# Routing and scattering tokens on 128 partitions instead of 98 in a fused attention, recurrence and expert kernel

**Profile.** The page is one execution under the profiler, slowest core; times in us unless marked ns, Lnnn a source line. Parts: engine busy times, 40 slices in busy tenths (PEclk is TensorE's granted clock), DMA queues, the critical chain, the costliest instruction groups (busy, mean ns, idle before and its releaser), DMA issues.

```text
span 4411.6 us, 92805 instructions
## 1 busy us (share of the span) xinstructions
PE 3892.0 (88%) x29823; PEld 2528.1 (57%) x29823; DVE 2886.9 (65%) x7300; ACT 2357.6 (53%) x4519; POOL 2694.3 (61%) x3113
## 2 busy tenths in 40 slices
PE   4999999999999999999999999993199999999996
PEld 3665756657566575665766757661155555555553
DVE  4664756647566476665766647663188888888885
ACT  2454554544545545455454554541076666666664
POOL 3464556546655466654666646654477777777777
PEclk9999999999999999999999999996599999999998
DMA  4111211112111121111211212110122222222221
GB/s 103 28 33 28 58 36 38 40 30 58 36 37 40 31 57 36 37 42 33 53 37 36 47 30 51 37 36 13 37 78 76 76 76 77 75 78 75 76 67 29
DMA packets 499016, 216.25 MB, mean 49 GB/s; under 512 B 370756, under 2 KB 472633, under 8 KB 498539
## 3 DMA queue, kind: packets, MB, share of 16 engines
q1 hardware_dynamic: 434794, 157.05, 15.0%
q0 software_dynamic: 63744, 53.26, 4.2%
HBM read 91.70 MB, written 89.99 MB: 41 GB/s over the span
## 4 chain that ended last, share of the span: by engine, by line
PE 46%; DVE 18%; DMA 13%; issue 10%; ACT 6%; POOL 4%; SPq 2%; POOLq 1%; DVEq 0%; ACTq 0%
DMA out_y<-orow,ids 11%; PE banks L1548 5%; PE banks L1579 4%; PE banks L1561 3%; PE banks L1625 3%; PE banks L1611 3%; DVE weighed L1461 3%; POOL out_y L778 2%; PE banks L1533 2%; PE banks L1589 2%; PE banks L1614 2%; DVE xrow L1450 2%; PE banks L1527 2%; PE banks L1641 2%; DVE mx L1093 2%
## 5 line engine op out<-in xcount | busy, mean ns | idle before, releaser
L717 POOL DMA_INDIRECT rows_scratch<-rows,pos_u x1096 | 1079.6, 985 | 781.2 <-issue 658.6
L778 POOL DMA_INDIRECT out_y<-orow,ids x896 | 928.8, 1037 | 328.1 <-issue 299.5
L990 ACT ACTIVATE g<-banks,bst 128x512 f32<-128x512 f32 x896 | 566.1, 685 | 161.5 <-PE banks L1895 161.3
L822 ACT ACTIVATE probs<-probs 128x392 f32<-128x392 f32 x512 | 273.1, 536 | 640.5 <-DVE probs L1097 624.6
L686 POOL TENSOR_SCALAR k_heads<-k_sb,const 128x392 f32<-128x392 f32 x516 | 323.9, 641 | 411.9 <-issue 326.3
L1895 PE MATMUL banks<-xs,wst 128*128 128x512 f32 x1792 | 468.1, 403 | 41.7 <-issue 36.0
L1548 PE MATMUL banks<-k_heads,q_diag 128*128 128x196 f32 x2048 | 460.4, 348 | 18.8 <-issue 16.6
L1906 PE MATMUL banks<-g,w2st 128*64 128x512 f32 x1792 | 433.9, 605 | 0.0
L1895 PEld LDWEIGHTS banks<-xs,wst 128*128 128x128 f32 x1792 | 320.0, 188 | 139.0 <-issue 76.3
L697 POOL TENSOR_SCALAR v_heads<-v_tok,const 128x256 f32<-128x256 f32 x516 | 281.1, 566 | 175.8 <-DVE v_tok L1086 160.0
L1548 PEld LDWEIGHTS banks<-k_heads,q_diag 128*128 128x128 f32 x2048 | 326.2, 190 | 39.7 <-issue 21.3
(11 more groups left out here) (236 smaller groups left out, 7284.1 us busy)
## 6 DMA issues: line engine op xcount, KB each, us to landing
v_all<-v_tok SPq DMA_DIRECT2D x1032, 32.0 KB
rl<-rows_scratch SPq DMA_DIRECT2D x224, 136.0 KB
w2st<-in_W2pair SPq DMA_DIRECT2D x224, 128.0 KB
x_in<-in_x SPq DMA_DIRECT2D x272, 98.0 KB
rows_scratch<-pad SPq DMA_DIRECT2D x16, 1632.0 KB, 8.0
rows_scratch<-rows,pos_u POOLq DMA_INDIRECT x1096, 2.2
out_y<-orow,ids POOLq DMA_INDIRECT x896
rows_scratch<-pad SPq DMA_DIRECT2D x1, 4352.0 KB, 17.1
```

Source lines behind the costliest of these rows:

```text
L717: nc.gpsimd.indirect_dma_start(rows_dram, bass.IndirectOffsetOnAxis(ap=pos_u[:, col:col + 1], axis=0), rows[:, col, :], None, bounds_check ...
L778: nc.gpsimd.indirect_dma_start(out_rows, bass.IndirectOffsetOnAxis(ap=ids[:, k % 4, r:r + 1], axis=0), orow[:, k % 4, r, :], None, bounds_ ...
L990: nc.scalar.activation(g[:, k % 2, j, :], bank(j), ACT.Gelu, bias=bst[:, k % 2, j % 2, j // 2:j // 2 + 1]).then_inc(g_done.h, 1)
```

**Old kernel.**

| | before |
|---|---|
| time, median of 3 runs (range) | 4411.06 us (4407.73 to 4418.74) |
| the profiled execution: its own time, its span | 4413.42 us, 4411.6 us |
| granted TensorE clock, mean over the span | 0.957 |
| TensorE busy | 3892.0 us, 88% |
| VectorE busy | 2886.9 us, 65% |
| GpSimd busy | 2694.3 us, 61% |
| ScalarE busy | 2357.6 us, 53% |
| GpSimd, the 1,096 indirect DMAs of the scatter (L717) | 1079.6 us, 985 ns each |

**Computes.**

```python
def _L0_conv_ref(x, ...):        # attention in 7x7 windows, 4 heads, plus depthwise 3x3, 5x5, 7x7 convolutions
    attn = softmax(einsum('bnqd,bnkd->bnqk', q, k) * HD ** (-0.5))
    x_spa = einsum('bnqk,bnkd->bnqd', attn, v)
    xw = BETA * 0.25 * (x_spa + c3 + c5 + c7) + shortcut2
    y = silu(xo @ ffn_in_w.T) @ ffn_out_w.T
    xo = THETA * y + xo
    return (xo - mu) / sqrt(var + EPS) * ln_g + ln_b             # first norm

def _L1_attn_ref(x_in, ...):     # 32 steps, one per image, over all positions
    h_new = tanh(x_in[t] @ W_ih.T + b_ih + b_hh + h @ W_hh.T)

def _L1_ffn_ref(x, ...):
    top_p, top_idx = top_k(softmax(xt @ Wr + br), 2)             # two of eight experts per token
    weights = top_p / top_p.sum(-1)
    y_e = gelu((norm(xt) * ln_g[e] + ln_b[e]) @ W1[e] + b1[e]) @ W2[e] + b2[e]
    return sum of weights * y_e over the two experts

x = _L0_conv_ref(x)
t = tokens(x)
t = t + _L1_attn_ref(_ln_t(t))   # _ln_t: the second norm
t = t + _L1_ffn_ref(_ln_t(t))    # its norm: the third; the expert part norms once more
```

**Change tried.** Tokens are now laid out on 128 partitions, in 25 blocks of 128 columns (the last has 64) across the chunk borders, so that a round has 50 columns to route and to scatter instead of 64. The rows are turned in 7 groups of four blocks instead of 8 chunks. The pieces for the placing of the tokens (two for each entry of `PICKS`) are 8 instead of 10. The third norm and the logits work in 7 pieces of up to 512 columns instead of 8 of 392; the third norm's variances are summed into 32 rows of one bank with one product a piece instead of two products on the halves of a bank. 22 columns are scattered late, 28 early.

```diff
-NG = 2 * UNITS
+PT = 128
+BLOCKS_T = -(-CHUNKS * CW // PT)
+NG = 2 * BLOCKS_T
+RG = -(-BLOCKS_T // 4)
+REST = CHUNKS * CW - (BLOCKS_T - 1) * PT
+QN = -(-NG // 4)
-PICKS = ((0, 13), (13, 26), (26, 39), (39, 52), (52, 64))
+PICKS = ((0, 13), (13, 26), (26, 39), (39, 50))
-LATE = 36
+LATE = 28
+def wide_of(g):
+    return min(4 * PT, CHUNKS * CW - 4 * PT * g)
+def last_chunk(g):
+    return (4 * PT * g + wide_of(g) - 1) // CW
+def in_group(g):
+    return min(8, NG - 8 * g)
+def late_by(c):
+    return min(4 * c, NG - LATE)
...
         def put_rows(c, n):
-            col = column_of(c, n)
-            nc.gpsimd.indirect_dma_start(rows_dram, bass.IndirectOffsetOnAxis(ap=pos_u[:, col:col + 1], axis=0),
-                                         rows[:, col, :], None, bounds_check=NBLOCKS * BLOCK - 1,
+            col = 8 * c + n
+            held = slice(0, PT if col // 2 < BLOCKS_T - 1 else REST)
+            nc.gpsimd.indirect_dma_start(rows_dram, bass.IndirectOffsetOnAxis(ap=pos_u[held, col:col + 1], axis=0),
+                                         rows[held, col, :], None, bounds_check=NBLOCKS * BLOCK - 1,
...
-                    scatter(i - 1, LATE + 4 * (c - 1), LATE + 4 * c)
+                    if late_by(c) > late_by(c - 1):
+                        scatter(i - 1, LATE + late_by(c - 1), LATE + late_by(c))
...
         def deviations(i, n, c):
+            if n == 2:
+                nc.scalar.activation(sq_wide[:, c % 2, 0:wide_of(c)], bank(c % 2)[:, 0:wide_of(c)], ACT.Square
+                                     ).then_inc(sq_done[2].h, 1)
+                return
...
-            nc.vector.tensor_tensor(lg[:], bank(5)[0:ROWS2].rearrange("p (n e) -> p n e", e=E),
-                                    r_small[0:ROWS2, 9, :].unsqueeze(2).broadcast_to(wide), ALU.mult
+            for q in range(4):
+                nc.vector.tensor_tensor(lg[:, 0:whole].rearrange("p (g q j) e -> p g q j e", q=4, j=2)[:, :, q],
+                                        turned[:, 0:RG - 1, q], ...)
+            nc.vector.tensor_tensor(lg[:, whole:NG], turned[:, RG - 1, 0],
+                                    r_small[:, 9, whole:NG].unsqueeze(2).broadcast_to([PT, 2, E]), ALU.mult
...
             elif n == 16:
-                ins = v.tensor_scalar(row(14), row(14), valid[:, 0:1], valid[:, 1:2], ALU.mult, ALU.add)
+                for held, cols in ((slice(0, PT), slice(0, NG - 2)), (slice(0, REST), slice(NG - 2, NG))):
+                    part = r_small[held, 14, cols]
+                    v.tensor_scalar(part, part, valid[held, 0:1], valid[held, 1:2], ALU.mult, ALU.add)
+                ins = v.memset(r_small[REST:PT, 14, NG - 2:NG], -1.0)
...
+        def third_variance(i, g):
+            pe.wait_ge(sq_done[2].h, sq_done[2].upto(i, g + 1))
+            if g == 0:
+                pe.wait_ge(sd_done[1].h, sd_done[1].upto(i, GRP))
+            lo = 2 * (RG - 1 - g)
+            mm(bank(2)[0:32, 0:wide_of(g)], piece_rows[:, lo:lo + 32], sq_wide[:, g % 2, 0:wide_of(g)],
+               start=(g == 0), stop=(g == RG - 1)).then_inc(var_mm[2].h, 1)
...
         def logits(i):
-            for c in range(CHUNKS):
-                lo, p = 16 * (3 - c // 2), 64 * (c % 2)
-                last = mm(bank(4)[p:p + 64, 0:CW], wr_rows[:, lo:lo + 64], t2[:, c * CW:c * CW + CW],
-                          start=(c < 2), stop=(c >= CHUNKS - 2))
+            for g in sorted(range(RG), key=lambda g: (g % 4, g)):
+                lo, p = 16 * (3 - g % 4), 64 * (g // 4)
+                last = mm(bank(4)[p:p + 64, 0:wide_of(g)], wr_rows[:, lo:lo + 64], t2[:, 4 * PT * g:4 * PT * g + wide_of(g)],
+                          start=(g % 4 == 0), stop=(g in (3, RG - 1)))
...
         def turn_variances(i):
-            for piece in range(2):
-                for grp in range(GRP):
-                    lo = (GRP * piece + grp) * 128
-                    last = nc.tensor.transpose(bank(4)[0:ROWS2, lo:lo + 128],
-                                               var_rows[:, grp, ROWS2 * piece:ROWS2 * piece + ROWS2], ident)
+            for q in range(4):
+                last = nc.tensor.transpose(bank(4)[:, 32 * q:32 * q + 32], var_rows[:, PT * q:PT * q + PT], ident[0:32, 0:32])
...
         def turn_rows(i, c, projecting=True):
-            for q in range(4):
-                last = nc.tensor.transpose(bank(1)[0:ROWS2, 128 * q:128 * q + 128],
-                                           t2[:, c * CW + ROWS2 * q:c * CW + ROWS2 * q + ROWS2], ident)
+            for q in range(in_group(c) // 2):
+                lo, wide = PT * (4 * c + q), PT if 4 * c + q < BLOCKS_T - 1 else REST
+                last = nc.tensor.transpose(bank(1)[0:wide, 128 * q:128 * q + 128], t2[:, lo:lo + wide], ident)
...
-                if 3 <= k < CHUNKS + 3:
-                    centred(i, 2, k - 3)
-                if k >= 4:
-                    variance(i, 2, k - 4)
+                for g in range(RG):
+                    if last_chunk(g) + 3 == k:
+                        centred(i, 2, g)
+                for g in range(RG):
+                    if last_chunk(g) + 4 == k:
+                        third_variance(i, g)
```

More of the change, by code:

```diff
@@ L77 @@
 K_HALF = K_PAIR + 3
-CONSTS = K_HALF + 2
+K_PIECE = K_HALF + 2
+CONSTS = K_PIECE + 32 + 2 * RG - 2
 S_BACK = 0
 S_RANK = S_BACK + 128 * 2 * GC
-S_ONE = S_RANK + ROWS2
-S_OWN = S_ONE + ROWS2
-S_ID = S_OWN + ROWS2
+S_ONE = S_RANK + PT
+S_OWN = S_ONE + PT
+S_ID = S_OWN + PT
 STAGED = S_ID + NG
@@ L151, in constants @@
             c[64 * j:64 * j + 64, K_MEAN + 2 * GC - 2 + 32 * copy + j] = 1.0 / CH
+    for j in range(2):
+        c[64 * j:64 * j + 64, K_PIECE + 2 * RG - 2 + j] = 1.0 / CH
     for h in range(HEADS):
@@ L181, in staged @@
                     c[64 * part + 32 * copy + 2 * row_of(k) + j, lo:lo + 64] = 1
[L182 to L185, removed]
+    c[:, S_RANK:S_RANK + PT] = np.triu(np.ones((PT, PT)), 1) + PICK * np.eye(PT)
+    c[:, S_ONE:S_ONE + PT] = 1
+    c[:, S_OWN:S_OWN + PT] = PICK * np.eye(PT)
     for n in range(NG):
-        q, u, m, r, j = n // 16, (n // 8) % 2, (n // 4) % 2, (n // 2) % 2, n % 2
-        s, w, t = p // TOK, 2 * q + j, p % TOK
-        c[0:ROWS2, S_ID + n] = (m * SIDE + (t // WS) * 8 + 4 * s + 2 * r + u) * SIDE + (t % WS) * 8 + w
+        col = PT * (n // 2) + np.arange(PT)
+        chunk, patch, t = col // CW, col % CW // TOK, col % TOK
+        m, r, u = chunk // 4, chunk // 2 % 2, chunk % 2
+        s, w = patch % 2, 2 * (patch // 2) + n % 2
+        c[:, S_ID + n] = (m * SIDE + (t // WS) * 8 + 4 * s + 2 * r + u) * SIDE + (t % WS) * 8 + w
     return c
@@ L295, in program @@
     from_rows = sa("from_rows", [128, 2 * GC, 128], F32R)
-    lg = sa("lg", [ROWS2, NG, EXPERTS])
-    oh1 = sa("oh1", [ROWS2, NG, EXPERTS])
+    lg = sa("lg", [PT, NG, EXPERTS])
+    oh1 = sa("oh1", [PT, NG, EXPERTS])
     r_small = sa("r_small", [128, 18, NG])
[L299 to L302, removed]
+    pos_u = sa("pos_u", [PT, NG], U32)
+    rows = sa("rows", [PT, NG, RW])
+    pick_b = sa("pick_b", [PT, 3, PT], BF16)
+    ones_h = sa("ones_h", [GROUPS, PT], F16)
     state = sa("state", [GROUPS, 16])
@@ L315, in program @@
     dev = xoT
-    lg_rows = sq[:, 0, :]
+    lg_rows = lnw[:, 0:4 * PT]
     rank_b, ones_b, own_b = (pick_b[:, k, :] for k in range(3))
@@ L404, in program @@
     u_done = sem("u_done", CHUNKS)
-    d_mm = [sem(f"d_mm{n}", CHUNKS) for n in range(3)]
-    sq_done = [sem(f"sq_done{n}", CHUNKS) for n in range(3)]
+    d_mm = [sem(f"d_mm{n}", (CHUNKS, CHUNKS, RG)[n]) for n in range(3)]
+    sq_done = [sem(f"sq_done{n}", (CHUNKS, CHUNKS, RG)[n]) for n in range(3)]
     dev_done = [sem(f"dev_done{n}", CHUNKS) for n in range(3)]
-    var_mm = [sem(f"var_mm{n}", CHUNKS) for n in range(3)]
+    var_mm = [sem(f"var_mm{n}", (CHUNKS, CHUNKS, RG)[n]) for n in range(3)]
     sd_done = [sem(f"sd_done{n}", GRP) for n in range(3)]
@@ L417, in program @@
     t2_done = sem("t2_done", CHUNKS)
-    vrow_done = sem("vrow_done", GRP)
+    vrow_done = sem("vrow_done", 1)
     vt_mm = sem("vt_mm", 1)
@@ L432, in program @@
     cols_done = sem("cols_done", 1)
[L433 to L436, removed]
+    trow_mm = sem("trow_mm", RG)
+    trow_done = sem("trow_done", RG)
+    described = sem("described", NG)
+    scattered = [pool_dma_sem(f"scattered{c}", in_group(c), 1) for c in range(RG)]
     E = EXPERTS
@@ L602, in _ @@
         sp.wait_ge(v_swapped[0].h, v_swapped[0].upto(ITERS, 8))
-        for c in range(CHUNKS):
-            sp.wait_ge(scattered[c].h, scattered[c].upto(ITERS, 8))
+        for c in range(RG):
+            sp.wait_ge(scattered[c].h, scattered[c].upto(ITERS, in_group(c)))
         end_of_phase1(sp)
@@ L757, in _ @@
         settle()
-        for c in range(CHUNKS):
+        for c in range(RG):
             put_rows(c, 0)
-        pool.wait_ge(described.h, described.upto(0, CHUNKS))
+        pool.wait_ge(described.h, described.upto(0, RG))
         attention_part(0, False)
@@ L766, in _ @@
```

(106 more changed lines are left out.)

86 lines of the change are left out of this document (41 added, 45 removed).

**Predicted.** TensorE was taken to set the pace in a round's attention, with scatters standing alone after the last round. From 4411 us, minus 22 in the rounds and 25 at the end, it expected 4364 us, between 4325 and 4400.

**After the run.** The edit saved 1.5% of the run time.

| | before | after |
|---|---|---|
| time, median | 4417.78 us (8 runs, 4407.73 to 4420.27) | 4349.92 us (7 runs, 4336.67 to 4356.01) |
| ratio to before, 95% interval | | 0.9845 (0.983 to 0.9861) |
| the profiled execution: its own time, its span | 4413.42 us, 4411.6 us | 4349.67 us, 4347.9 us |
| granted TensorE clock, mean over the span | 0.957 | 0.965 |

The account below looks back on a forecast made before the run.

Parts of the forecast that it names:

- free of cost beside attention: Attention in each round: GpSimd's scatters run beside it and cost nothing there; only after the last round do they stand alone.
- 22 us in sixteen: The sixteen rounds of attention, token work and routing: net 1.4 us less per round, 22 us in all.
- 1.6 us a round on the path: Token part of each round: serial variance product and wider logits put 1.6 us more on the path.
- some of the 2.2 us is hidden: Third norm's variance as one serial product: about 6.7 us instead of 4.5, part of the extra 2.2 us hidden.
- The logits: Token part: four steps pair 512 columns instead of 392, going from 2.9 to about 3.7 us per round.
- 3.0 us a round less on TensorE: Attention in each round: routing 50 columns saves 1.9 us, turning tokens with 25 transposes saves 1.1 us.
- The end: End of first phase: twenty fewer scatters save 21 us, shorter routing steps 4 us; together 25 us.
- the wait behind the last scatter: End of first phase: the 22.44 us behind the last scatters were claimed to stay.
- That 128 rows cost GpSimd what 98 do: Scatters at the end of the first phase: 128 rows taken to cost GpSimd the same as 98.
- the way to 4430 us: Third norm's burst exposed, 3 us more per round, and attention gives half: near 4430 us; no chance of its own.

**Why the time fell, and why the prediction came close.**

The kernel went from 4417.8 to 4349.9 us (ratio 0.9845). The prediction said 4364 us, from two gains: 22 us in the sixteen rounds and 25 us at the end of the first phase. Direction and range were right, and so was the size of the end. The rounds gave 41 us, and for another reason than was given; that the total came out near the forecast is luck.

- **The main cause was not in the prediction.** It called GpSimd's scatters free of cost beside attention, gave them no term in the token part, and did not ask what starts behind them. In a round's token part GpSimd first sends half of the early scatters and then regroups the rows of the next input images, four copies of 4.2 us in all. That half was 18 scatters and is 14, so the copies start about 5.5 us earlier, ahead of the first norm instead of on top of it. Under the copies VectorE's cast and two subtractions for the first norm took 3.05 us instead of 0.99; TensorE stood idle for them (2.11 us) and then ran at a granted clock of 0.50. Together that is 3.18 us in every round, some 51 us in sixteen, in the stretch from the feed-forward layer to the recurrence. Moving the copies alone in the kernel before (13 scatters ahead of them instead of 18) shortened that stretch from 40.86 to 37.68 us, which is the changed kernel's, and took 30 us off the time. Moving them back in the changed kernel (18 scatters ahead of them) made the stretch 41.00 us and cost 39 us. The whole time moved by less than the 51 us because TensorE spent more rounds at half clock elsewhere when the stretch was short; so this cause is worth 30 to 39 of the 68 us. The Trainium skill's page "SBUF — State Buffer" (section "SBUF: two separate sides") says that GpSimd and VectorE share one pair of ports as an exclusive lock, which VectorE wants for two-port modes and, against a GpSimd operation that reads SBUF, for two inputs from SBUF, and that the later of the two is blocked while the other's instruction lasts. The traces agree: a cast or subtraction, with operands all in SBUF, that began beside a copy ended 0.12 us (cast) or 0.20 to 0.21 us (subtraction) after that copy did, in every round of both kernels with the overlap, and an operation with one input from a PSUM bank took the same 0.56 us in the middle of the regrouping. That the cast runs in a two-port mode is shown by no run.
- **The rounds: "22 us in sixteen".** Without the moved copies the rounds gave nothing. The changed kernel with the copies moved back took 26.7 us less than the kernel before, and the end of the first phase alone is 27.3 us shorter in its trace. Its round takes 182.75 us where the kernel before takes 182.68: attention and convolution are 2.39 us shorter, the part from the recurrence on 2.31 us longer, and the stretch between 0.14 us longer (with the spells at half clock as they fell in that run).
- **Token part: "1.6 us a round on the path".** Wrong in size: it cost 2.31 us (1.29 from the recurrence to the logits, 1.02 behind them). The prediction said that the third norm's variance, one product over 3,136 columns in series instead of two halves side by side, takes 2.2 us more and that "some of the 2.2 us is hidden". That step failed. With that product split into two halves again the changed kernel took 4303.8 us, 46 us less, and 2.35 us of a round's fall stood in this stretch, where the variance itself became 2.5 us shorter; so almost nothing of it was hidden. The pieces of 512 columns had a gain of 1.06 us against it, which the prediction did not see. The logits were read rightly: 2.9 us became 3.6, forecast 3.7. For the halves, the Trainium skill's page "TensorEngine Tiling (Array Packing)", section "Key Properties", says that different tiles of the array can work in parallel. The trace agrees, with 3.9 us for the halves and 6.4 us for the whole.
- **Attention: "3.0 us a round less on TensorE".** The stretches from the first score matmul to the feed-forward layer fell by 1.55 us. Turning 128 tokens took no less than turning 98: in the units of attention without routing the pitch stayed (26.58 us from unit 5 to unit 15 before, 26.62 after), and only the eighth group that fell away showed, 0.6 us ahead of the last unit, where 1.1 us were forecast. The routing saved 1.1 us around units 21 to 24 and 1.1 us behind the last unit and gave back 0.5 us among units 15 to 20 and 24 to 29, so 1.7 us where 1.9 were forecast. And the first units ran at half clock in 12 of 15 rounds instead of 4, at 1.65 us each, 0.87 us a round on the mean.
- **The end: "25 us".** Right in size, 27.3 us, with a price read wrongly. The prediction took 1.04 us for each of the last 64 scatters, from the first one's issue to the 22.44 us behind them. But GpSimd issues ahead of its work, and 15.15 of these 22.44 us are scatters still running: one costs 1.26 us. The last scatters fell from 80.75 us (64) to 63.40 us (50), the late ones ahead of the last routing from 36.1 us (28) to 28.3 us (22), together 25.2 us where 21 were forecast. The routing between them gave 5.3 us, forecast 4, and the wait behind the last scatter, which was to stay, rose from 7.3 to 9.1 us. That 128 rows cost GpSimd what 98 do was right: 987 ns beside 985.
- **The sum** came close because a forgotten gain of 51 us stood against an attention part and a token part that were both forecast too well, by 23 and 11 us. Of the way to 4430 us that the prediction named, one half came: attention gave about half of its forecast, but the token part cost 0.7 us a round more than counted, not 3.

Open: no run isolates the end or attention's routing; they are read from the traces. What decides where the clock falls was not found. The second phase was 2 to 5 us longer in all four other kernels than in the kernel before, with the expert code unchanged; nothing was tried on it.

**What to carry to other kernels.**

When a change makes an engine off the critical path faster, look up what that engine does next and what will stand beside it at the new time: here that was worth more than the work that was removed from the rounds. Before calling a change in token layout a gain, check for every product whether it stays side by side with another one; 2.35 us a round went to a product that had been two halves. Before taking a price from a chain of waits, look up when the engine itself finished: a queue can be issued long before it is worked off. And time won in one stretch can be given back in the next by the clock, so that two runs with the same saving differ in the total.

**What the runs showed of the hardware.**

- GpSimd's elementwise copies hold up VectorE's cast (0.86 us instead of 0.26) and its subtractions from SBUF (2.19 us instead of 0.72 for two). The single instructions show that each waits for the copy beside it and runs behind it: the cast ended 0.12 us after its copy, a subtraction 0.21 us. A copy that began during a subtraction took 1.14 us instead of 1.03. The kernel before:

```profile
2030.99 1.04 POOL L671 TENSOR_SCALAR xo<-x_in 98x1024 f32<-98x1024 f32 x1 [0.23 <-DMA rows_scratch<-rows,pos_u]
2031.29 0.86 DVE L1123 CAST rs_parts<-lnw 128x196 fp32r<-128x196 f32 x1
2032.02 1.04 POOL L671 TENSOR_SCALAR xo<-x_in 98x1024 f32<-98x1024 f32 x1
2032.19 1.07 DVE L1127 TENSOR_TENSOR rs_parts<-lnw,rs_parts 32x196 fp32r<-32x196 f32 x1
2033.03 1.14 POOL L671 TENSOR_SCALAR xo<-x_in 98x1024 f32<-98x1024 f32 x1
2033.27 1.11 DVE L1127 TENSOR_TENSOR rs_parts<-lnw,rs_parts 32x196 fp32r<-32x196 f32 x1
```

- One indirect DMA of the scatter takes GpSimd 1.26 us (98 rows) or 1.27 us (128 rows) from start to start at the end of the first phase, about 0.97 us of it busy, and its issuing ran 15.15 us ahead of its work there.
- The granted clock fell to half at the start of attention in 4 of 15 rounds in the kernel before, 12 in the kernel after, 15 in the kernel before with the copies earlier, 9 in the kernel after with the copies later, and 14 in the kernel after with the variance in halves. In all these 75 rounds TensorE stood idle for the same 1.92 us, from 4.56 us behind the first score matmul on; in 54 of them the clock fell, 6.4 to 8.2 us behind that matmul, and in 21 it stayed at 1.00. The hits shift when other stretches change in length; what decides it was not found. Part of the spread of the changed kernel's runs (4336.67 to 4356.01 us) may be this; that was only argued.
